# Moving the next batch's score-operand scaling by a few steps, splitting one low part around a root, and giving one context sum another PSUM bank

### Which function is being tuned?

```python
# attention with one sign-times-mean number per feature in place of projections
xh = x.reshape(B, T, 4, 512)                    # T = 256
Q, K, V = xh * q_bind, xh * k_bind, xh * v_bind
scores = einsum('bthd,bshd->bhts', Q, K) * 512 ** -0.5
attn = where(causal, sigmoid(scores * 4.0), 0.0)
x = layernorm(x + einsum('bhts,bshd->bthd', attn, V))
# linear cross attention, channels = 256 rows, positions = 2048 columns, 8 heads of 64
qh = softmax(Wq @ x, axis=-2) * 64 ** -0.5      # over the 64 of a head
kh = softmax(Wk @ ctx, axis=-1)                 # over the positions
vh = Wv @ ctx
context = einsum('bhdn,bhen->bhde', kh, vh)
out = Wo @ einsum('bhde,bhdn->bhen', context, qh) + bo
x = layernorm(x + out / norm(out, axis=1) * g * 16)
# 4 experts of rank 16, the best 2 by a router
mid = einsum('tf,erf->ter', x, A)
delta = gates-weighted sum of einsum('ter,eor->teo', mid, B) * 4.0
x = layernorm(x + delta)
```

### What does the change do?

DVE's four pieces of `xd_make` for the next batch move from steps 4, 5, 6, 7 of `linear` to steps 7, 8, 9, 12, and the statistics that stood in step 12 move to step 14. On POOL, the low part of the third ctx chunk is made in two halves, one ahead of the last root and one behind it. The fourth head's context sum is collected in bank 3 in place of bank 5, which the third head's sum also uses.

```diff
 def bank_of(stage, n, m=0):
-    return {"qk": 4, "av": 6 + m, "k": m, "g": 5, "mt": 4 if n < 3 else 7,
+    return {"qk": 4, "av": 6 + m, "k": m, "g": 3 if n == 3 else 5, "mt": 4 if n < 3 else 7,
             "et": m % 2 if n < 2 else (5, 1, 6, 7)[m] if n == 2 else 6 + m % 2,
             "q": n % 3, "qt": 3 + n % 2, "y": 5 + 2 * (n % 2), "yt": 6,
...
                     xv_make(nxt, 0, [1])
                 y_root(i, 6)
                 if nxt is not None:
-                    c_split_lo(nxt, 2)
+                    c_split_lo(nxt, 2, [0])
                 y_root(i, 7)
                 if nxt is not None:
+                    c_split_lo(nxt, 2, [1])
                     c_split_lo(nxt, 3)
...
             def linear(i, nxt):
-                ahead = {4: lambda: xd_make(nxt, 0, [0]), 5: lambda: xd_make(nxt, 0, [1]),
-                         6: lambda: xd_make(nxt, 1, [0]), 7: lambda: xd_make(nxt, 1, [1])}
+                ahead = {7: lambda: xd_make(nxt, 0, [0]), 8: lambda: xd_make(nxt, 0, [1]),
+                         9: lambda: xd_make(nxt, 1, [0]), 12: lambda: xd_make(nxt, 1, [1])}
...
                     qt_lo_part(i, s - 3)
-                    if s == 12:
+                    if s == 14:
                         z_stats(i, 0)
```

### Where does the old version spend its time?

One profiled execution on the slowest core, in us unless ns is written; L12 is line 12 of the kernel. 1 busy time (PEld: TensorE's weight loads), 2 busy tenths in 40 slices (PEclk: granted clock), 3 DMA queues, 4 the chain that ended last, 5 costly groups with the idle time before them and its releaser, 6 DMA issues.

```text
span 2536.7 us, 50331 instructions
## 1 busy us (share of the span) xinstructions
PE 2397.7 (95%) x15300; PEld 2079.9 (82%) x15300; DVE 1937.9 (76%) x4446; ACT 1493.7 (59%) x4754; POOL 1023.0 (40%) x833
## 2 busy tenths in 40 slices
PE   4999999999999999999999999999999999999995
PEld 3888888888888888888888888888788888888884
DVE  6577877878687777877878777777877778778775
ACT  2383765747557474664737657475574846647373
POOL 5162451625425253361624526154251533615241
PEclk7999999999999999999999999999999999999997
DMA  5111121202212212122111212112122121221100
GB/s 202 42 46 55 68 101 68 84 28 74 84 68 92 75 35 67 68 92 76 52 50 70 99 68 84 40 63 84 68 92 75 35 67 68 92 76 61 41 35 34
DMA packets 51404, 176.33 MB, mean 70 GB/s; under 512 B 5024, under 2 KB 5152, under 8 KB 46752
## 3 DMA queue, kind: packets, MB, share of 16 engines
q1 hardware_dynamic: 51104, 172.70, 19.4%
HBM read 139.13 MB, written 33.55 MB: 68 GB/s over the span
## 4 chain that ended last, share of the span: by engine, by line
PE 49%; issue 24%; POOL 20%; ACT 3%; DVE 2%; POOLq 1%; DMA 0%; ACTq 0%; SPq 0%; DVEq 0%
PE bank L354 9%; PE bank L356 9%; PE bank L355 9%; POOL e_buf L971 7%; PE bank L376 6%; PE bank L365 5%; POOL c_part L936 5%; POOL yr L976 3%; PE bank L398 3%; POOL c_part L960 3%; PE bank L492 2%; PE bank L446 2%; POOL xv L956 2%; ACT e_buf L690 1%; ACT c_part L744 1%
## 5 line engine op out<-in xcount | busy, mean ns | idle before, releaser
L756 ACT ACTIVATE e_buf<-bank,qmin 128x64 f32<-128x64 f32 x1024 | 310.2, 323 | 176.3 <-DVE e_buf L1289 175.1
L971 POOL TENSOR_TENSOR e_buf<-e_buf,qrden 128x512 f32<-128x512 f32 x256 | 270.1, 1055 | 255.2 <-DVE qrden L1304 249.6
L354 PE MATMUL bank<-m_part,t_part 128*128 128x256 f32 x1024 | 311.9, 305 | 38.9 <-DVE t_part L1313 38.9
L354 PE MATMUL bank<-ct_part,t_part 128*128 128x256 f32 x1024 | 308.8, 302 | 19.3 <-DVE t_part L1162 18.2
L356 PE MATMUL bank<-ct_part,t_part 128*128 128x256 f32 x1024 | 289.8, 283 | 0.0
L355 PE MATMUL bank<-ct_part,t_part 128*128 128x256 f32 x1024 | 289.7, 283 | 0.0
L355 PE MATMUL bank<-m_part,t_part 128*128 128x256 f32 x1024 | 289.2, 282 | 0.0
L356 PE MATMUL bank<-m_part,t_part 128*128 128x256 f32 x1024 | 289.2, 282 | 0.0
L1162 DVE TENSOR_TENSOR t_part<-bank,t_part 128x512 fp32r<-128x512 f32 x256 | 173.8, 690 | 132.0 <-ACT t_part L701 129.6
L966 POOL TENSOR_TENSOR rstd<-ve,minus_half 128x2 f32<-128x2 f32 x48 | 33.2, 691 | 563.2 <-DVE ve L1203 560.5
L701 ACT ACTIVATE t_part<-bank 128x512 fp32r<-128x512 f32 x256 | 149.7, 598 | 178.3 <-PE bank L356 152.2
(11 more groups left out here) (153 smaller groups left out, 7129.5 us busy)
## 6 DMA issues: line engine op xcount, KB each, us to landing
xt_buf<-in_xt SPq DMA_DIRECT2D x64, 512.0 KB, 5.8
raw<-in_ctx SPq DMA_DIRECT2D x64, 512.0 KB, 5.2
xa<-in_x SPq DMA_DIRECT2D x64, 512.0 KB, 4.9
raw<-in_ctxt SPq DMA_DIRECT2D x64, 512.0 KB, 3.3
out<-x SPq DMA_DIRECT2D x32, 1024.0 KB, 4.1
vb<-in_bv_v SPq DMA_DIRECT2D x1, 1024.0 KB, 7.4
x<-in_bt SPq DMA_DIRECT2D x1, 1024.0 KB, 9.0
x<-in_art SPq DMA_DIRECT2D x1, 544.0 KB, 8.1
```

The lines of the kernel that those rows point to most:

```text
L354: mm(dst, stat(HI), mov(HI), start=first, stop=False)
L756: one = activation(e_buf[:, o + h * LD:o + (h + 1) * LD], bank("q", s)[:, h * LD:(h + 1) * LD], ACT.Exp, bias=qmin[:, s % 2, h:h + 1], sca ...
L971: tt(v, v, qrden[:, n % 2, :].unsqueeze(2).to_broadcast([P, LH, LD]), ALU.mult).then_inc(q_norm, 1)
```

### How long did it take before?

| what | value |
|---|---|
| time, median of 3 | 2537.84 us (2537.69 to 2538.26) |
| the profiled execution | 2538.43 us, span 2536.7 us |
| PE busy | 2397.7 us, 95% |
| PE weight loads busy | 2079.9 us, 82% |
| DVE busy | 1937.9 us, 76% |
| ACT busy | 1493.7 us, 59% |
| POOL busy | 1023.0 us, 40% |
| granted TensorE clock, mean | 0.989 of full speed |
| DMA | 68 GB/s over the span |

### Faster or slower?

Faster: a run takes 2.7% less time than it did.

The changed kernel takes 2470.53 us (median of 4, 2469.31 to 2470.84) against 2538.05 us (median of 4): 67.5 us less, a ratio of 0.9733 with a 95% interval of 0.9721 to 0.9744. That is more than the 56 us forecast, and 0.5 us inside the lower edge of the range (2470 to 2502 us).

The account below looks back on a forecast made before the run. TensorE, 95% busy, sets the time, idling in `linear` only at gaps that return every batch. Sum: 35 - 4 + 18 + 7 = 56 us less, 2482 us, range 2470 to 2502 us.

Parts of the forecast that it names:

- moving the scaling: Steps 5 and 6 of `linear`: two 1.2 us waits for the turned tile's low part go in 15 batches, about 35 us.
- the split around the last root: Last root, with one half of `c_part` ahead of it, starts 1.2 us earlier: 15 x 1.2 = 18 us go.
- the other bank: Fourth context sum: 16 waits of 0.8 us, 13.2 us, go; about half, 7 us, counted, as the query product follows.
- The three waits: PE's waits for the turned tile's low part (38.9 us), behind the last root (1.4 us each), before the fourth context sum (13.2 us).
- The 4 us: Given back from the 35 us of the moved scaling, for lateness in steps 9 to 14 of `linear`.
- The 3.20 us of a scaling pair: Steps 5 and 6: a scaling piece made while POOL writes a 2.4 us low part takes 3.20 us.
- The opposite case: POOL's ctx low parts and `xv` drift into the moved pieces, 3.2 us each: 74 us of new waits, 2587 us; slower 0.02.

### Why was the prediction right, and what was mis-sized?

The forecast was 2482 us, 56 us less than before: 35 - 4 us from moving the scaling, 18 us from the split around the last root, 7 us from the other bank. Measured were 2470.53 us, 67.5 us less. The three waits and what ends them were named rightly; all three terms came out short, and the time stays in the range (2470 to 2502 us) by only 0.5 us.

The main cause of the gain: DVE's scaling of the next x^T (a tensor_scalar, SBUF to SBUF) is held while a POOL operation that began before it still runs, and in steps 4 and 5 of `linear` those were POOL's 2.4 us low parts of x and the multiply next to each. TensorE then stood 2.4 us a batch for the turned tile's low part that DVE makes before and behind the scaling. With the moved scaling alone the kernel took 2499.75 us against 2537.98, 38.2 of the 67.5 us. POOL's operations in those two steps before the change, and the two scaling instructions of step 4 and of step 5 (shortest, median and longest duration in ns, then the first and last start):

```profile
1366.02 2.40 POOL L960 TENSOR_TENSOR c_part<-xa,c_part 128x1024 fp32r<-128x1024 f32 x1 [0.55 <-ACT c_part L744]
1368.37 1.11 POOL L971 TENSOR_TENSOR e_buf<-e_buf,qrden 128x512 f32<-128x512 f32 x1
1371.07 1.04 POOL L971 TENSOR_TENSOR e_buf<-e_buf,qrden 128x512 f32<-128x512 f32 x1 [1.59 <-DVE qrden L1304]
1372.07 2.45 POOL L960 TENSOR_TENSOR c_part<-xa,c_part 128x1024 fp32r<-128x1024 f32 x1
```

```profile
L1105 DVE TENSOR_SCALAR xd<-xt_buf,dcol x2: 1130/1315/1500, 1367.1 to 1368.5; 128x256 f32<-128x256 f32 x2
```

```profile
L1105 DVE TENSOR_SCALAR xd<-xt_buf,dcol x2: 791/1638/2485, 1371.5 to 1372.2; 128x256 f32<-128x256 f32 x2
```

An instruction that takes 0.35 us on a free stretch took 2.49 us when it started at 1372.2, just behind the start of the low part (1372.07 to 1374.52), and ended at about 1374.7; the one before it, 0.79 us from 1371.47, ended 0.15 us after the multiply ahead of the low part (1372.11). That it is POOL's part, and not the load of DVE in these steps, was shown by leaving the scaling where it was and moving one low part from step 5 to step 8: the pair of instructions fell from 3.20 to 1.06 us and the time by 27.3 us. That it is not the steps was shown from the other side: with the scaling placed on POOL's 1.3 us low parts of the next ctx in steps 10, 11, 13 and 14 the kernel took 2501.03 us, 30 us more than the change, and the four pairs took 6.05 us a batch in place of 3.3 us.

This is what the Trainium skill states, SBUF — State Buffer, section "Who interferes with whom": VectorE in its two-port mode, which a `tensor_scalar` can enter, and GpSimd want the same pair of ports, and the one that starts later is blocked until the other's instruction ends. The trace agrees in the end times: in steps 4 and 5 DVE's held instructions end 0.14 to 0.15 us after POOL's operations. DVE's subtraction for `t_part`, with one source in PSUM, was not held: it took 0.63 to 0.69 us all 256 times in the kernel before.

Point by point:

- The 38.9 us wait for the low part was forecast to lose 35 us, with 4 us given back for lateness in steps 9 to 14. It lost 37.2 us, down to 1.7 us. The 4 us were the mis-sized term: each moved pair took 0.6 or 1.06 us, against the 1.05 us assumed, and DVE's pauses took up the rest. What did come new is 0.18 us in ten of the batches, right behind a two-element maximum that POOL holds (told below), and not at the moved pairs. The move of the statistics, part of the same edit, does nothing: with it taken back the kernel took 2471.36 us.
- The last root was forecast to start 1.2 us earlier, 18 us in all. It started 1.38 us earlier, PE's wait fell by 20.8 us, and 20.2 us were measured with the split alone (interval 16 to 24 us). The step that was short counted only the half low part; the root also no longer sits behind the completion that POOL waits for after both halves to free the raw buffer (0.24 us between them and the root; behind the first half alone it is 0.11 us).
- The other bank was forecast to give half of 13.2 us, 7 us, because the first query product would next want POOL's low part of x. That product did wait for it, but only 0.2 us a batch, so that 9.8 us of waits went; 8.2 us were measured with the bank alone, an interval of about 5 to 11 us. The mechanism was right; the half was a guess, 3 us short by the waits, and 7 us is within the interval of what was measured:

```profile
1311.28 2.41 POOL L960 TENSOR_TENSOR c_part<-xa,c_part 128x1024 fp32r<-128x1024 f32 x1 [5.15 <-ACT c_part L744]
1311.44 0.47 ACT L708 ACTIVATE gs<-bank,krden 128x256 f32<-128x256 f32 x1 [0.24 <-PE bank L356]
...
1313.74 0.50 PE L354 MATMUL bank<-wq,c_part 128*128 128x512 f32 x1 [0.23 <-POOL c_part L960]
```

  POOL's low part ends at 1313.69 and the product starts at 1313.74 with 0.23 us of idle before it; the copy (L708) at 1311.44 is off PE's way.
- The forecast was short by 11.5 us in all. By the time of each part alone its terms were short by 7.2 us (38.2 against 31), 2.2 us (20.2 against 18) and 1.2 us (8.2 against 7); only the first is clear of the noise. By the waits it is 6.2 us (the 4 us given back and 2.2 us more of the wait itself), 2.8 and 2.8 us. That the three waits fell by 67.8 us, just what the span lost, is closer than the waits can be trusted: with the scaling moved alone the kernel gained 38.2 us where this wait fell by 34.4 us, as a wait costs TensorE about 0.24 us more than the profile shows for it, and small waits elsewhere, at the start of the call too, moved as well.
- The 3.20 us of a scaling pair, taken as the price beside a 2.4 us low part, was the multiply and the low part together, 0.79 and 2.49 us; the other pair beside a low part, in step 4, took 2.55 us.
- The opposite case, POOL's low parts of the next ctx drifting into the moved pairs and costing 4.9 us a batch, did not come about in the change. Its mechanism is real, though its size was too large: with the scaling placed beside four of these low parts the loss was 2.0 us a batch. They last 1.3 us, and the forecast had taken 3.20 us for each pair, as beside a 2.4 us one.

### What carries over to other kernels?

Where TensorE is busy over 90% of the time, list its waits that come once a batch and ask of each what ends it; cutting three of 2.4, 1.4 and 0.8 us of 154 us gave 67 us, and separate waits add up. Here a DVE operation much longer than its own median (2.49 against 0.35 us) was a hint to look at what POOL does in the same microsecond; either of the two can be the one to move, as moving one POOL operation alone gave 27 us here. An inverse root or other short answer that TensorE waits for belongs ahead of the bulk work of its engine, even if the bulk has to be cut in two for it.

### What did the hardware show beyond what was expected?

A tensor_scalar as small as 128x2 is held too. In the changed kernel, DVE's maximum over the norms (L1322), 0.17 us elsewhere, and POOL's low part at the same time:

```profile
1336.61 1.20 DVE L1322 TENSOR_SCALAR yssm<-yss 128x2 f32<-128x2 f32 x1 [0.58 <-ACT ybuf L777]
```

```profile
1335.39 2.40 POOL L960 TENSOR_TENSOR c_part<-xa,c_part 128x1024 fp32r<-128x1024 f32 x1
```

It started at 1336.61 and ended at 1337.81, with the POOL operation's end at 1337.79, and the 0.18 us for which PE waits in ten of the batches come right behind it, at 1339.18; that this delay is their cause is read from the order of the operations and was not tried. Nothing marks such a delay as a wait in the profile: the held operation counts as busy, so DVE's busy time fell by 39.5 us although it does the same work as before.
